# The first 16 partitions of two weight tensors loaded by narrow DMAs of their own, in other places of the load queue

## Chip, cores and metric

The kernel runs on all 8 cores of one Trainium2 chip. Each core holds 16 of the 128 images and its own copy of the weights, and there is no traffic between cores. The metric is the device time in microseconds of the slowest core.

## What is computed

The reference, cut to what matters here:

```
y = depthwise 3x3 conv(x) + b, summed over 8x8 windows / 64          # 64 tokens per image, C = 128
h = concat(cls_tok, y)                                               # 65 tokens
h = h + attn(layernorm(h))        # W_proj -> 4 streams, 3 causal FFT convolutions, each gated by a stream
h = h + moe(layernorm(h))         # 8 experts 128 -> 512 -> 128, gelu, top 2 mixed, two layer norms of its own
# moe: xn = layer_norm(x); o_e = gelu(xn @ W1[e] + b1[e]) @ W2[e] + b2[e] for every expert e, float32
```

## The kernel before

A core's 16 images are 8 tiles of two images (128 tokens). One tile of x is 4 MB: 8 pixel rows `r` of 512 KB, each loaded by one DMA of SP into `xb[:, t % 3, r, :]` in the order `LOAD_ORDER` = 0, 7, 1, 3, 2, 4, 5, 6. There are three buffers, so tile `t` can be loaded when tile `t - 3` has been used (`stat_transposed`).

For each tile DVE and POOL add pixel rows (line 553) and POOL adds columns (line 595); PE transposes the sums (`stat_T`, line 767), ACT copies them (`stat_copy`), and DVE makes the convolution of them (`conv`, lines 1085 to 1090). Then come pooling, the mixer (a chain of `dft` on PE, `products` on DVE, `idft` on PE, `y` on DVE, three times), two norms, and the experts: `ffn1` on PE, gelu on ACT, `ffn2` on PE, `scale` on ACT, `add` on POOL. The tiles go through in five groups of 1, 2, 2, 2, 1 tiles.

Group 0 multiplies by w1 as it arrives. For the groups after it w1 is split into two parts, `w1_hi` (ACT, stage `split_hi`) and `w1_lo` (POOL, stage `split_lo`, line 636). w1 arrives in a staging area, `w1_stage`, which is the second half (rows 4 to 7) of x buffer 1. So the weights can come only when tile 1 has been used, and rows 4 to 7 of tile 4, which needs the same place, only when all of group 0's `ffn1` and both splits of all 8 experts are done.

Every engine runs a fixed list of stages in the order that a planner wrote at build time (`ORDER`); an engine that waits holds all that stands behind in its list. The parts of the lists that matter here, which the change leaves as they are:

- SP: small constants; x tile 0; mixer weights; x tiles 1 and 2; a wait for tile 1 (line 522); for each expert e 256 KB of w1 and 256 KB of w2 (lines 524, 525); `out_gr` and `out_br` (line 527); x tile 3; rows 0 to 3 of tile 4; the waits for `ffn1`, `w1_hi` and `w1_lo` (the last is line 533); rows 4 to 7 of tile 4; tiles 5 to 7.
- ACT: `split_hi` 0, 1, 2, `xhat` of group 0, `split_hi` 3, `xn` and `base` of group 0, `split_hi` 4, then group 0's gelus, with the copy of tile 2's last sum between them.
- POOL: `split_lo` 0, 1, `std1` of group 0 (lines 565, 569; `xhat` waits for it), `split_lo` 2, column adds of tile 2, `split_lo` 3, 4, 5, column adds of tile 3, `split_lo` 6, row adds of tile 3, `split_lo` 7.
- PE: `xhat_T` and `gate` of group 0, `ffn1` of expert 0, the last transposes of tile 2, then group 0's experts with the transposes, projection and mixer of group 1 between them.
- DVE: `conv` of group 1 with `top2` of group 0 (it needs `gate`) in its middle, `pool` of group 1, a row add of tile 3, and so on.

Of the kernel before, what the change touches and what calls it, by code (L numbers as in the profile page):

```python
# [15 lines left out]
P = 128  # L16
# [53 lines left out]
LOAD_ORDER = (0, 7, 1, 3, 2, 4, 5, 6)  # L70

STAGE_TILE, STAGE_ROW = 1, POOL // 2
ROW_PLAN = ((1, 3), (2, 4), (1, 5), (1, 2), (1, 6))
ROW_AFTER = {2: (0,), 3: (1, 2), 4: (3,)}
ROW_ADDS = len(ROW_PLAN)
COL_ADDS = 3
# [6 lines left out]
def columns(g):  # L83

    return GROUP_TILES[g] * P + (CLS_COLS if g == 0 else 0)
# [19 lines left out]
def stage_graph():  # L105
# [53 lines left out]
    for g in range(NG):  # L159
# [4 lines left out]
        for t in range(GROUP_START[g], last_t + 1):  # L164
            for r, (dst, src) in enumerate(ROW_PLAN):
                pool = (t, r) in POOL_ROWS
# [168 lines left out]
def build(nc, x, cls_row, cls_col_d, conv_w, conv_b, w_proj, w_filt, w_gate, w1, b1, w2, b2_blocks,  # L335
          ln_g, ln_b, out_g, out_b, ident_d, centre_d, dft_d, idft_d, pe_mats_d, iota_d, out):
    ctx = ExitStack()
    with ctx:
        def sb(name, shape, dt=F32):
            return ctx.enter_context(nc.sbuf_tensor(name, shape, dt))  # L340

        def sem(name):
            return ctx.enter_context(nc.semaphore(name))

        def wait(eng, s, value):

            if value > 0:
                eng.wait_ge(s, value)
# [10 lines left out]
        w2s = sb("w2s", [P, NE, NHC, CH])  # L359
# [19 lines left out]
        w1_stage = xb[:, STAGE_TILE, STAGE_ROW:POOL, :].rearrange("p r n -> p (r n)")\  # L379
# [81 lines left out]
        S = {n: sem(n) for n in """consts_loaded mixer_loaded out_w_loaded fills coef_steps  # L461
            col_sums stat_transposed stat_copied conv_steps
            pooled_ready pooled_transposed h0_ready norm_steps projected proj_copied
            spectrum_ready product_ready product_summed filtered y_ready
            h1_ready base_normed xhat_ready xhat_transposed xnT_ready xn_hi_ready xn_lo_ready logits_ready
            w1_hi_ready w1_lo_ready expert_scaled
            gate_steps delta_ready tanh_ready mask_steps conf_ready conf_transposed confT_ready
            bias_ready base_ready ffn1_done gelu_done ffn2_done ffn_added
            out_norm_steps out_normed out_scaled out_summed out_stored
# [4 lines left out]
        w1_loaded = [sem(f"w1_loaded{e}") for e in range(NE)]  # L474
        w2_loaded = [sem(f"w2_loaded{e}") for e in range(NE)]
# [26 lines left out]
        @block.sync  # L502
        def _(eng):
            def load_rows(t, rows):
                row = x.rearrange("b (i r) (j w) c -> b i r j (w c)", r=POOL, w=POOL)
                if t >= XBUFS:

                    eng.wait_ge(S["stat_transposed"], 3 * (t - XBUFS + 1))
                for r in rows:
                    eng.dma_start(xb[:, t % XBUFS, r, :],  # L510
                                  row[t * IMG:(t + 1) * IMG, :, r].rearrange("b i j c -> (b i) j c"))\
                        .then_inc(x_row[t % XBUFS][r], XROW)

            for dst, src in consts:
                eng.dma_start(dst, src).then_inc(S["consts_loaded"], 16)  # L515
            load_rows(0, LOAD_ORDER)
            for dst, src in mixer_w:
                eng.dma_start(dst, src).then_inc(S["mixer_loaded"], 16)
            for t in range(1, XBUFS):
                load_rows(t, LOAD_ORDER)  # L520

            eng.wait_ge(S["stat_transposed"], 3 * (STAGE_TILE + 1))
            for e in range(NE):
                eng.dma_start(w1_stage[:, e, :], w1[:, e, :]).then_inc(w1_loaded[e], 16)  # L524
                eng.dma_start(w2s[:, e, :, :], w2[:, e, :, :]).then_inc(w2_loaded[e], 16)  # L525
            for dst, src in out_w:
                eng.dma_start(dst, src).then_inc(S["out_w_loaded"], 16)
            load_rows(XBUFS, LOAD_ORDER)
            load_rows(XBUFS + STAGE_TILE, [r for r in LOAD_ORDER if r < STAGE_ROW])

            eng.wait_ge(S["ffn1_done"], PAIRS * NE)
            eng.wait_ge(S["w1_hi_ready"], NE)
            eng.wait_ge(S["w1_lo_ready"], NE)
            load_rows(XBUFS + STAGE_TILE, [r for r in LOAD_ORDER if r >= STAGE_ROW])
            for t in range(XBUFS + STAGE_TILE + 1, TILES):
                load_rows(t, LOAD_ORDER)

            eng.wait_ge(S["cls_out_steps"], CLS_OUT + 16)
            eng.wait_ge(S["out_stored"], 16 * IMG * NG)

        def add_rows(eng, t, n):

            b, use = t % XBUFS, t // XBUFS + 1
            dst, src = ROW_PLAN[n]
            if n in ROW_AFTER:
# [118 lines left out]
        def _(eng):  # L664
            def mm(o, lhsT, rhs, start=True, stop=True):
                return nc.tensor.matmul(o, lhsT, rhs, start=start, stop=stop)  # L666

            def ffn1(g, e, p):


                n, par, cols = PAIRS * (NE * g + e) + p, g % 2, columns(g)
                if g == 0 and p == 0:
                    eng.wait_ge(w1_loaded[e], 16)
                    if e == 0:
                        eng.wait_ge(S["xnT_ready"], 1)

                        eng.wait_ge(S["cls_steps"], CLS["col"])
                if g > 0 and e == 0 and p == 0:
                    eng.wait_ge(S["xn_lo_ready"], g)
                if g == 1 and p == 0:  # L680
                    eng.wait_ge(S["w1_hi_ready"], e + 1)
                    eng.wait_ge(S["w1_lo_ready"], e + 1)

                wait(eng, S["gelu_done"], n - 1)
                for c in range(2):
                    hc = 2 * p + c
                    h, o = slice(hc * P, (hc + 1) * P), bank[FFN1_BANK[p]][:, c * FFN1_COLS:c * FFN1_COLS + cols]
                    if g == 0:
                        last = mm(o, w1_stage[:, e, h], xn_f[:, 0:cols])
                    else:  # L690
                        mm(o, w1_hi[:, e, h], xn_hi[:, par, 0:cols], True, False)
                        mm(o, w1_hi[:, e, h], xn_lo[:, par, 0:cols], False, False)
                        last = mm(o, w1_lo[:, e, h], xn_hi[:, par, 0:cols], False, True)
                last.then_inc(S["ffn1_done"], 1)

            def ffn2(g, e, t):
                if t == 0:
                    eng.wait_ge(S["gelu_done"], 2 * NE * g + 2 * e + 2)

                    wait(eng, S["expert_scaled"], NE * g + e - 1)  # L700
                    if g == 0:
                        eng.wait_ge(w2_loaded[e], 16)
                        if e == 1:

                            eng.wait_ge(S["cls_steps"], CLS["confT"])
                    if g == 1 and e == 0:

                        eng.wait_ge(S["cls_out_steps"], 1)
                for hc in range(NHC):
                    last = mm(bank[FFN2_BANK[e % 2]][:, t * CH:(t + 1) * CH], hid[:, e % 2, hc, t * P:(t + 1) * P],  # L710
                              w2s[:, e, hc, :], hc == 0, hc == NHC - 1)
                if t == GROUP_TILES[g] - 1:
                    last.then_inc(S["ffn2_done"], 1)

            for stage, g, k in ORDER["PE"]:
# [112 lines left out]
                if stage == "ffn1":  # L828
                    ffn1(g, *k)
                if stage == "ffn2":  # L830
                    ffn2(g, *k)
# [3 lines left out]
        def _(eng):  # L835
            def act(o, i, f=ACT.Copy, **kw):
                return nc.scalar.activation(o, i, f, **kw)  # L837
# [28 lines left out]
            for stage, g, k in ORDER["ACT"]:  # L866
# [30 lines left out]
                if stage == "split_hi":  # L897

                    eng.wait_ge(w1_loaded[k], 16)
                    act(w1_hi[:, k, :], w1_stage[:, k, :]).then_inc(S["w1_hi_ready"], 1)  # L900
                if stage == "stat_copy":
                    place, t = STAT_ORDER.index(k), g
# [52 lines left out]
                if stage == "scale":  # L955
                    e = k
# [287 lines left out]
```

## Time and profile before

| | us |
|---|---|
| timed runs | 293.04, 297.46, 295.41; median 295.41 |
| profiled execution, slowest core (1), first to last instruction | 290.1 |
| profiled execution, fastest core (4) | 283.5 |
| busy: PE, DVE, POOL, ACT | 215.9, 187.0, 175.9, 118.5 |
| DMA: moved, mean rate | 39.94 MB, 138 GB/s |

The profile lists no time of its own for the profiled execution beside its span; the median of the timed runs lies 5.3 us above the span of the slowest core. All instants below count from the start of the span of the core named. A row with PE, DVE, ACT, POOL is work on that engine; SPq is the time in which SP issues a DMA. A number in square brackets is how long the engine stood idle just before, and whose work ended that.

### The profile page before, as it was taken

To read this page: it belongs to the slowest core of one execution; us is meant where nothing else is said; L and a number is where in the kernel's file an instruction comes from. 1 tells how busy PE (TensorE), PEld (TensorE's weight loads), DVE (VectorE), ACT (ScalarE), POOL (GpSimd) and SP (SyncE) were. 2 spreads that over 40 slices of the span, in tenths; PEclk is the share of its full clock that TensorE was granted. 3 is DMA by queue.
4 is the path that set the end of the run, shared out by engine and by line. 5 is a ranking of instruction groups with operands and counts; after the bars stand their busy time and mean duration, and the time that the engine had idled before them with its cause. 6 is when DMAs were issued, how large, how long until landed. Compare 5 with 4: busy or idle time off the path is not lost.

```text
span 290.1 us, 4689 instructions; the slowest of 8 cores (283.5 to 290.1 us)
## 1 busy us (share of the span) xinstructions
PE 215.9 (74%) x1573; PEld 193.7 (67%) x1573; DVE 187.0 (64%) x518; ACT 118.5 (41%) x324; POOL 175.9 (61%) x210
## 2 busy tenths in 40 slices
PE   0587073866597879827899886875799999999990
PEld 0267071755496778617778885864689889989990
DVE  0216998479983599998948989999996333331000
ACT  0240011122566511134444446535515964576760
POOL 3269756977656697987897969935502451214423
PEclk9999665999759989975999999799999999999998
DMA  2999999999979976999999950000000000000000
GB/s 81 232 243 233 242 243 238 244 222 218 264 193 263 248 210 166 245 243 250 247 251 257 254 139 2 1 0 2 19 0 2 0 3 18 2 1 2 18 1 9
DMA packets 15384, 39.94 MB, mean 138 GB/s; under 512 B 2784, under 2 KB 4864, under 8 KB 15360
## 3 DMA queue, kind: packets, MB, share of 16 engines
q1 hardware_dynamic: 14144, 39.11, 55.7%
q10 hardware_dynamic: 1216, 0.53, 0.9%
q8 instruction: 12, 0.20, 0.3%
q14 instruction: 12, 0.10, 0.1%
HBM read 39.11 MB, written 0.53 MB: 137 GB/s over the span
## 4 chain that ended last, share of the span: by engine, by line
DVE 20%; PE 20%; SPq 18%; DMA 18%; POOL 9%; issue 6%; ACT 5%; ACTq 1%; POOLq 0%; DVEq 0%
PE bank L666 20%; DMA xb<-in_x 18%; DVE pooled L1090 11%; SPq L510 10%; POOL xb L595 3%; SPq L524 3%; ACT hid L837 3%; DVE xb L553 3%; POOL xb L553 2%; SPq L515 2%; SPq L525 2%; ACTq L975 1%; DVE prod L1165 1%; DVE prod L1157 1%; POOL ot L578 1%
## 5 line engine op out<-in xcount | busy, mean ns | idle before, releaser
L837 ACT ACTIVATE hid<-bank,b1s 128x256 f32<-128x256 f32 (+2 forms) x160 | 58.0, 433 | 53.9 <-PE bank L666 48.9
L1090 DVE SCALAR_TENSOR_TENSOR pooled<-stat,coef,pooled 128x252 f32<-128x252 f32 (+5 forms) x115 | 68.3, 654 | 0.0
L666 PE MATMUL bank<-w2s,hid 128*128 128x128 f32 x512 | 67.9, 282 | 0.2 <-ACT scaled L837 0.2
L666 PEld LDWEIGHTS bank<-w2s,hid 128*128 128x128 f32 x512 | 63.3, 197 | 1.7 <-issue 1.5
L595 POOL TENSOR_TENSOR xb<-xb 128x128 f32<-128x128 f32 (+1 forms) x72 | 53.6, 751 | 9.1 <-DMA xb<-in_x 3.9
L652 POOL TENSOR_TENSOR acc<-acc,scaled 128x256 f32<-128x256 f32 (+1 forms) x40 | 25.7, 643 | 48.3 <-ACT scaled L837 47.2
L553 POOL TENSOR_TENSOR xb<-xb 128x1024 f32<-128x1024 f32 x16 | 38.2, 2391 | 15.5 <-DMA xb<-in_x 8.5
L666 PE MATMUL bank<-xn_hi,w_hi 128*128 128x256 f32 (+1 forms) x128 | 40.5, 316 | 6.4 <-DVE xn_lo L1183 4.2
L553 DVE TENSOR_TENSOR xb<-xb 128x1024 f32<-128x1024 f32 x24 | 33.8, 1414 | 14.2 <-DMA xb<-in_x 13.9
L666 PE MATMUL bank<-xn_lo,w_hi 128*128 128x256 f32 (+1 forms) x128 | 37.1, 290 | 0.0
L666 PE MATMUL bank<-xn_hi,w_lo 128*128 128x256 f32 (+1 forms) x128 | 37.0, 289 | 0.0
L666 PEld LDWEIGHTS bank<-xn_hi,w_hi 128*128 128x128 f32 x128 | 25.9, 202 | 8.0 <-DVE xn_lo L1183 4.3
L837 ACT ACTIVATE stat<-bank 128x384 f32<-128x384 f32 x24 | 11.8, 492 | 37.2 <-PE bank L767 30.8
L666 PEld LDWEIGHTS bank<-xn_lo,w_hi 128*128 128x128 f32 x128 | 26.0, 203 | 0.0
L666 PEld LDWEIGHTS bank<-xn_hi,w_lo 128*128 128x128 f32 x128 | 25.8, 202 | 0.0
L837 ACT ACTIVATE scaled<-bank,conf 128x128 f32<-128x128 f32 x64 | 20.5, 382 | 9.8 <-PE bank L666 8.8
L666 PE MATMUL bank<-wc,ident_sb 128*128 128x128 f32 x180 | 24.1, 290 | 0.0
L666 PEld LDWEIGHTS bank<-wc,ident_sb 128*128 128x128 f32 x180 | 23.2, 208 | 0.0
L1165 DVE TENSOR_TENSOR prod<-prod 128x128 f32<-128x128 f32 x48 | 20.4, 466 | 0.8
L1157 DVE TENSOR_TENSOR prod<-bank,filt_re 128x256 f32<-128x256 f32 x24 | 10.1, 419 | 16.5 <-PE bank L666 16.5
L666 PE MATMUL bank<-prod,idft_sb 128*128 128x128 f32 x96 | 16.6, 292 | 5.2 <-DVE prod L1165 4.9
L767 PE MATMUL bank<-ident_sb,xb 128*128 128x128 f32 x72 | 14.2, 314 | 7.6 <-POOL xb L595 6.5
(129 smaller groups left out, 308.6 us busy)
## 6 DMA issues: line engine op xcount, KB each, us to landing
xb<-in_x SPq DMA_DIRECT2D x64, 512.0 KB, 20.6
xb<-in_w SPq DMA_DIRECT2D x8, 256.0 KB, 7.7
w2s<-in_w SPq DMA_DIRECT2D x8, 256.0 KB, 7.6
out_dram<-ot ACTq DMA_DIRECT2D x6, 64.0 KB, 2.2
hid<-in_w_proj SPq DMA_DIRECT2D x1, 256.0 KB, 5.4
hid<-in_pe_mats SPq DMA_DIRECT2D x1, 256.0 KB, 5.2
hid<-in_w_filt SPq DMA_DIRECT2D x1, 192.0 KB, 5.4
dft_sb<-in_dft SPq DMA_DIRECT2D x1, 128.0 KB, 15.6
```

Source lines behind the costliest of these rows:

```text
L510: eng.dma_start(xb[:, t % XBUFS, r, :], row[t * IMG:(t + 1) * IMG, :, r].rearrange("b i j c -> (b i) j c"))\
L515: eng.dma_start(dst, src).then_inc(S["consts_loaded"], 16)
L524: eng.dma_start(w1_stage[:, e, :], w1[:, e, :]).then_inc(w1_loaded[e], 16)
L553: eng.tensor_tensor(xb[:, b, dst, :], xb[:, b, dst, :], xb[:, b, src, :], ALU.add).then_inc(row_sum[b][n], 1)
L595: eng.tensor_tensor(dst, dst, src, ALU.add).then_inc(S["col_sums"], 1)
L652: eng.tensor_tensor(acc[:, g % 2, 0:nt], acc[:, g % 2, 0:nt], scaled[:, k % 2, 0:nt, :], ALU.add)\
L666: return nc.tensor.matmul(o, lhsT, rhs, start=start, stop=stop)
L767: last = nc.tensor.transpose(bank[STAT_BANK][:, n * P:(n + 1) * P], xb[:, t % XBUFS, STAT_ROW[k], a:a + CH], ident[:, :])
L837: return nc.scalar.activation(o, i, f, **kw)
L1090: V.scalar_tensor_tensor(out=dst, in0=src, scalar=coef[:, a, b:b + 1], in1=dst, op0=ALU.mult, op1=ALU.add).then_inc(s, 1)
L1157: V.tensor_tensor(prod[:, 2 * m:2 * m + 2, t], CHAIN[t][:, 0:2 * CH].rearrange("p (z c) -> p z c", z=2), f[:, k, :].unsqueeze(1).to_broadc ...
L1165: V.tensor_tensor(prod[:, m, t], prod[:, m, t], prod[:, 3 - m, t], op)\
```

## The change

Partitions 0 to 15 of w2 and of w1 are no longer part of the 16 weight loads. Those now carry partitions 16 to 127 (112 of them, 224 KB in place of 256 KB). For w2, a DMA of 4 partitions (64 KB, all experts) and one of 12 partitions (192 KB) are issued between the constants and x tile 0. For w1, two such DMAs are issued behind `out_gr` and `out_br`, ahead of x tile 3. The number of bytes is the same. `ffn1` of expert 0, `ffn2` of expert 0 and `split_hi` of expert 0 wait for the new DMAs also. All lists of stages are the same.

```diff
+HEAD, BODY = ((0, 4), (4, 16)), 16
 ...
             for dst, src in consts:
                 eng.dma_start(dst, src).then_inc(S["consts_loaded"], 16)
+            for lo, hi in HEAD:
+                eng.dma_start(w2s[lo:hi, :, :, :], w2[lo:hi, :, :, :]).then_inc(S["w2_head_loaded"], 16)
             load_rows(0, LOAD_ORDER)
 ...
             for e in range(NE):
-                eng.dma_start(w1_stage[:, e, :], w1[:, e, :]).then_inc(w1_loaded[e], 16)
-                eng.dma_start(w2s[:, e, :, :], w2[:, e, :, :]).then_inc(w2_loaded[e], 16)
+                eng.dma_start(w1_stage[BODY:P, e, :], w1[BODY:P, e, :]).then_inc(w1_loaded[e], 16)
+                eng.dma_start(w2s[BODY:P, e, :, :], w2[BODY:P, e, :, :]).then_inc(w2_loaded[e], 16)
             for dst, src in out_w:
                 eng.dma_start(dst, src).then_inc(S["out_w_loaded"], 16)
+            for lo, hi in HEAD:
+                eng.dma_start(w1_stage[lo:hi, :, :], w1[lo:hi, :, :]).then_inc(S["w1_head_loaded"], 16)
             load_rows(XBUFS, LOAD_ORDER)
 ...
                 if g == 0 and p == 0:
                     eng.wait_ge(w1_loaded[e], 16)
                     if e == 0:
+                        eng.wait_ge(S["w1_head_loaded"], 16 * len(HEAD))
 ...
                     if g == 0:
                         eng.wait_ge(w2_loaded[e], 16)
+                        if e == 0:
+                            eng.wait_ge(S["w2_head_loaded"], 16 * len(HEAD))
 ...
                 if stage == "split_hi":
                     eng.wait_ge(w1_loaded[k], 16)
+                    if k == 0:
+                        eng.wait_ge(S["w1_head_loaded"], 16 * len(HEAD))
                     act(w1_hi[:, k, :], w1_stage[:, k, :]).then_inc(S["w1_hi_ready"], 1)
```

## Rows read from the trace of the kernel before

**Rows 1.** Spans and mean granted clock of three cores.

```profile
core 1: 290.1 us, clock 0.919
core 4: 283.5 us, clock 0.902
core 7: 287.4 us, clock 0.897
```

**Rows 2.** Chain that ended last, slowest core: start us, us, what.

```profile
85.69 16.31 DMA xb<-in_x
...
108.46 1.28 POOL w_lo L636
...
109.89 0.54 SPq L510
...
111.43 7.94 DMA xb<-in_x
...
122.73 0.42 DVE pooled L1085
```

**Rows 3.** Issue of `out_br`, its landing; tile 3's first row, its landing.

```profile
L527 SPq DMA_DIRECT2D out_br<-in_out_b x1: 1063/1063/1063, 75.4 to 75.4; - x1
DMA to landing us min/median/max: 12.1/12.1/12.1
...
L510 SPq DMA_DIRECT2D xb<-in_x x1: 542/542/542, 76.5 to 76.5; - x1
DMA to landing us min/median/max: 13.1/13.1/13.1
```

**Rows 4.** ACT in order of time, 66 to 76 us, slowest core.

```profile
66.16 0.63 ACT L837 ACTIVATE w_hi<-xb 128x512 fp32r<-128x512 f32 x1 [1.38 <-DMA xb<-in_w]
...
72.58 0.49 ACT L837 ACTIVATE xhat<-h,shift,rstd 128x128 f32<-128x128 f32 x1 [0.28 <-POOL shift L569]
...
75.71 0.44 ACT L837 ACTIVATE xn_f<-bank,ln_bc,ln_gc 128x128 f32<-128x128 f32 x1
```

**Rows 5.** POOL in order of time: first split, then the deviations.

```profile
66.87 1.27 POOL L636 TENSOR_TENSOR w_lo<-xb,w_hi 128x512 fp32r<-128x512 f32 x1 [0.87 <-ACT w_hi L837]
...
71.88 0.66 POOL L569 TENSOR_TENSOR shift<-rstd,shift 128x2 f32<-128x2 f32 x1
...
98.13 0.73 POOL L565 TENSOR_TENSOR rstd<-rstd,neg_half 128x2 f32<-128x2 f32 x1 [2.12 <-DVE shift L1000]
```

**Rows 6.** DVE in order of time: its waits for x rows.

```profile
95.78 1.31 DVE L553 TENSOR_TENSOR xb<-xb 128x1024 f32<-128x1024 f32 x1 [5.86 <-DMA xb<-in_x]
...
100.00 1.22 DVE L553 TENSOR_TENSOR xb<-xb 128x1024 f32<-128x1024 f32 x1 [1.95 <-DMA xb<-in_x]
...
119.47 3.34 DVE L553 TENSOR_TENSOR xb<-xb 128x1024 f32<-128x1024 f32 x1 [0.54 <-DMA xb<-in_x]
```

**Rows 7.** PE in order of time: first `ffn1`, two idle stretches.

```profile
76.65 2.07 PE L666 MATMUL bank<-xn_f,xb 128*128 128x129 f32 x8
...
93.06 0.55 PE L767 MATMUL bank<-ident_sb,xb 128*128 128x128 f32 x3 [1.91 <-POOL xb L595]
...
99.63 0.71 PE L666 MATMUL bank<-xp,dft_sb 128*128 128x128 f32 x4 [1.24 <-ACT xp L837]
```

**Rows 8.** Windows: us, busy of PE, PEld, DVE, ACT, POOL, clock, DMA, GB/s.

```profile
14.00:28.00 14.00, 12.01 (x88) 10.04 (x86) 4.84 (x8) 3.65 (x8) 10.80 (x16) 1.00 1.04 239
...
165.00:203.00 38.00, 28.26 (x211) 25.78 (x210) 36.22 (x87) 18.61 (x52) 26.97 (x28) 0.96 0.16 39
203.00:240.00 37.00, 34.05 (x276) 31.60 (x275) 23.87 (x98) 19.75 (x54) 13.16 (x20) 1.00 0.03 6
```

**Rows 9.** Core 7: issue of `out_br`, landings, `xn`, DVE's wait.

```profile
L527 SPq DMA_DIRECT2D out_br<-in_out_b x1: 1236/1236/1236, 74.3 to 74.3; - x1
...
DMA to landing us min/median/max: 7.1/9.5/11.9
...
72.62 0.45 ACT L837 ACTIVATE xn_f<-bank,ln_bc,ln_gc 128x128 f32<-128x128 f32 x1
...
94.31 1.23 DVE L553 TENSOR_TENSOR xb<-xb 128x1024 f32<-128x1024 f32 x1 [7.39 <-DMA xb<-in_x]
```

More of the change, by code:

```diff
@@ L465, in build @@
             h1_ready base_normed xhat_ready xhat_transposed xnT_ready xn_hi_ready xn_lo_ready logits_ready
-            w1_hi_ready w1_lo_ready expert_scaled
+            w1_hi_ready w1_lo_ready expert_scaled w1_head_loaded w2_head_loaded
             gate_steps delta_ready tanh_ready mask_steps conf_ready conf_transposed confT_ready
```

## The prediction

> **What bounds the kernel now.** I read the spans first: the slowest core needs 290.1 us, the fastest 283.5 [rows 1]. I forecast the slowest core and add the difference to the timed median: 295.41 - 290.1 = 5.3 us. Next the chain of work that ended last. Between 85.69 and 102.00 it is a DMA, a row of x tile 3. Then it goes through POOL, ends there in the last `split_lo` (108.46 + 1.28 = 109.74), and that lets SP issue the second half of tile 4 (109.89); the row that DVE needs lands at 111.43 + 7.94 = 119.37, and the convolution of group 2 begins at 122.73 [rows 2]. So up to 122 us the time is set by the load queue and by the gate in it. Behind that, the windows show DVE at 36.22 of 38 us up to 203 us and PE at 34.05 of 37 after it, with the DMA engines nearly idle [rows 8]. Nothing there waits for a load, so whatever moves the start of the convolution of group 2 moves the end by as much.
>
> While x is loaded the queue moves 239 GB/s, 512 KB in 2.14 us [rows 8]. Spread over 16 engines that is about 15 GB/s each, so a share of 16 KB on one engine takes 1.1 us.
>
> **Part 1: w2's head ahead of x tile 0.** Two more DMAs to issue and 256 KB in front of x. If all engines share them, tiles 0 to 2 land 1.1 us later (256 KB at 239 GB/s). If the narrow DMAs use one engine for each partition and both begin at the same engine, four engines take 2 x 16 KB, and each row, which is complete when its last engine is, lands up to 2.2 us later. So 0 to 2.2 us up to 66 us. This has a cover: ACT will stand at `split_hi` 0 until long after that (part 3). It costs nothing in the sum; without that cover it would be up to 2.2 us. `ffn2`'s wait for the head is met 60 us ahead.
>
> **Part 2: 16 weight loads of 224 KB.** They take 0.5 MB less from the queue, 0.26 MB of it moved in front of x and 0.26 MB behind them. Everything up to and with w1's head is the same number of bytes as before up to and with `out_br`. 112 partitions are seven for each of 16 engines; that they run at the same rate is an assumption, as no load before has this form. I take nothing for it, and 1 us either way as bounds.
>
> **Part 3: w1's head behind all the weights; the wait of `split_hi` 0.** This is the term that decides. Before, ACT's first split began at 66.16, as soon as w1 of expert 0 had landed [rows 4]. Now it also needs the head. In the queue the head stands between `out_br`, which landed at 75.4 + 12.1 = 87.5 us, and the first row of tile 3, which landed at 76.5 + 13.1 = 89.6 us [rows 3]. With the bytes ahead unchanged I take 87.5 for it. The upper bound is 89.6 (its engines are the last ones and take 2.2 us more); the lower 85.3, if they are early ones by as much.
>
> Who stands behind: on ACT the splits 1 and 2, `xhat`, `xn` and all gelus of group 0; on POOL the `split_lo`s and, behind the first two, `std1`, for which `xhat` waits; on PE the transposes of tile 2 and group 1's mixer, behind the gate and `ffn1`; on DVE half the convolution of group 1, behind `top2`. Walk it from the head's landing, H:
> - `split_lo` 0 begins 0.7 us after `split_hi` 0 did (66.87 against 66.16) and takes 1.27 [rows 4, 5]; two of them end at H + 3.2.
> - The deviations then take 0.73 and about 0.45, for DVE stands idle then as at 98.13 (beside a busy DVE the second took 0.66) [rows 5]: H + 4.4 is the start of `xhat`.
> - `xhat`, its transpose beside `split_hi` 3, then `xn`: about 1.05 us, two ACT instructions of 0.49 and 0.63 [rows 4]. `xn` begins at H + 5.45 = 92.95, against 75.71 [rows 4]. That is 17.2 us later.
>
> What of these 17.2 us is given back: PE's idle stretches that had a load for their cause. It waited 1.91 us for POOL's adds of tile 3 and 1.24 for `xp`, which came late because DVE had waited for tile 3 [rows 7]. Tile 3 lands at its old time, or up to 2.2 us after, and now waits for the compute, so both go. Later DVE's wait of 0.54 for tile 4 goes too [rows 6]: the gate opens when POOL ends `split_lo` 7, which is about 12 us later, and DVE arrives 13.6 later. The rest of PE's work there is one dense list that starts 17.2 us later: 17.2 - 1.91 - 1.24 - 0.54 = 13.5 us.
>
> DVE alone has more to give back, 5.86 + 1.95 + 0.54 = 8.35 us [rows 6]; but its products wait for `dft`, which stands in PE's list behind `ffn1` of experts 5 and 6. So I take PE's sum; DVE's is the lower bound, 17.2 - 8.35 = 8.9 us.
>
> A check on another core: on core 7 `out_br` landed at 74.3 + 11.9 = 86.2, and `xn` began at 72.62 [rows 9]; 86.2 + 5.45 - 72.62 = 19.0 us later. It has larger waits to give back (DVE 7.39 [rows 9]), so between 11 and 16 us remain on 287.4 us: 298 to 303. The slowest stays near 303.5.
>
> **Sum.** 290.1 + 13.5 = 303.6 us of span, with 5.3 around it 308.9 us. Against the median that is 13.5 us more, 4.6%.
>
> **Rivals.**
>
> *A. The stall is a PE-list stall of 13.5 us* (above): 308.9; with H between its bounds 306.7 to 311.0. For it speaks that ACT, POOL, PE and DVE all have group 0's `xn` ahead of them in a fixed order.
>
> *B. DVE's slack counts, not PE's.* If PE, whose list then has no waits for slow arrivals, catches up so that DVE's own waits are what is saved, 8.9 us stay: 304.3. Against it: PE is dense from 76.65 on, and its second idle stretch is small [rows 7].
>
> *C. Not slower.* The mechanism is the spread between DMA engines. A row lands when its last engine is done. If the four engines without any head were the late ones, they would carry 16 x 2 KB = 32 KB less each, 2.2 us, and tile 3, which is in the chain [rows 2], lands 2.2 us earlier. If in addition group 0's experts could slip without cost, the time would be 295.4 - 2.2 = 293.2 us. It decides at the head: xn is not delayed only for H up to 70.3, and even DVE's whole slack allows no more than H = 78.6; but the head is issued after 76.4 (75.4 + 1.06) [rows 3]. So this needs the experts of group 0 to be off the path, against the chain, which goes through `split_lo` 7 [rows 2]. That the wait does nothing, as if the narrow loads reported before landing, would give the same or 295.4.
>
> The Trainium skill says (DMA: Bandwidth & Descriptors, the section on why a DMA increments its semaphore by 16) that such a DMA runs on the largest number of engines up to 16 that divides the outer sizes, the lowest-numbered ones. By that rule 4 partitions go to engines 0 to 3, 12 to engines 0 to 11, 112 to all, and engines 12 to 15 are the relieved ones; nothing in the trace of before has fewer than 16 engines.
>
> *D. The narrow DMAs are slow.* If the one of 12 partitions runs on 4 engines, those take 64 KB for each head: 4.3 us in place of 2.2, and H is up to 2.2 + 2.2 = 4.4 us later again on them: 313. If each runs on one engine, 256 KB on it take 17 us, twice: over 325.
>
> **How the numbers follow.** A 0.74, B 0.12, C 0.05, D 0.09. The likeliest gives 308.9. The range leaves out C and the far part of D: from 302.5, which is B with H at its lower bound (304.3 - 2.2, rounded), to 314.0, D's near case and A with weights 1 us slower. About 2%, 5.9 us, is what a measurement of this kernel can tell: slower by more begins at 301.3. A, B and D lie above it, but B with an early head and a large slack may fall below, so slower 0.91, within 2% 0.06, faster 0.03.
>
> **What the changed profile would show.** `split_hi` 0 near 87.5 us with an idle ACT of some 20 us before it, released by a DMA of w1; `xn` of group 0 near 93 instead of 75.7; DVE idle for some 15 us before `top2`; no DVE wait for tile 3; the last `split_lo` near 121 to 123; a hole of over 10 us in DMA traffic before tile 4's second half; the convolution of group 2 near 136; and from there the old picture, 13 us later. I am wrong if `split_hi` 0 begins before 80, or if the convolution of group 2 starts less than 8 us later than 122.73, or if the stretch after it has a different length.

## The result

The changed kernel is slower. Two timed runs of it took 305.2 and 306.7 us; the median of all five is 311.9, since in the other three two or four cores ran at a lower granted clock (near 0.83), and the ratio leaves those three out. The ratio to the kernel before is 1.042, with a 95% interval of 1.029 to 1.055. The forecast was 308.9 us, a ratio of 1.046.

The spans of three cores in the profiled execution; core 4 is now the slowest, and core 1, on which the forecast was worked out, takes 303.5 us (290.1 before [rows 1], forecast 303.6):

```profile
core 1: 303.5 us, clock 0.894
core 2: 295.2 us, clock 0.893
core 4: 304.7 us, clock 0.884
```

The page's lines of DMA busy share and rate over 40 slices of 7.6 us, core 4. The hole at slices 15 and 16 (43 and 0 GB/s) is the time in which SP stands at the gate of tile 4, the waits that must end before rows 4 to 7 of that tile may be loaded:

```profile
DMA  4999999879899910699999994000000000000000
GB/s 107 189 266 254 266 266 274 229 146 255 212 237 248 229 43 0 150 237 239 237 239 239 249 241 115 3 0 0 2 18 2 0 1 19 2 0 1 19 1 9
```

The chain that ended last, core 4 (start, us, what). Where a row of x tile 3 stood before [rows 2], a load of w1 stands now, and ACT's first split takes over from it. The last rows are the chain ahead of the convolution of group 2:

```profile
72.56 16.08 DMA xb<-in_w
88.72 0.64 ACT w_hi L846
...
92.89 0.50 ACT xhat L846
...
113.56 0.55 PE bank L776 x3
...
121.34 10.35 PE bank L672 x70
...
131.91 1.22 DVE xb L559
...
136.34 0.48 DVE pooled L1096
```

Before, the chain reached that convolution through the last `split_lo` and the load behind the gate [rows 2]. Now it goes through the column adds on POOL, the transposes and the experts and mixer of PE's list, and DVE: the gate opens late, but nothing in the chain waits for it.

ACT in order of time on core 1, the answer to [rows 4]. The first row is `split_hi` 0 to 2 in one: it began at 86.52 in place of 66.16, after 19.68 us of idle that a DMA of w1 ended. `xn` began at 91.75 in place of 75.71, 16.0 us later:

```profile
86.52 1.67 ACT L846 ACTIVATE w_hi<-xb 128x512 fp32r<-128x512 f32 x3 [19.68 <-DMA xb<-in_w]
90.69 0.49 ACT L846 ACTIVATE xhat<-h,shift,rstd 128x128 f32<-128x128 f32 x1 [2.50 <-POOL shift L575]
...
91.75 0.46 ACT L846 ACTIVATE xn_f<-bank,ln_bc,ln_gc 128x128 f32<-128x128 f32 x1
```

The other engines on core 4. Each stands for about 20 us: POOL before `split_lo` 0, PE before the transpose of `xhat`, DVE before `top2` of group 0. The later rows show `split_lo` 7, SP's issue of the second half of tile 4, and the start of the convolution of group 2 (122.73 on core 1 before [rows 2]):

```profile
89.43 2.48 POOL L642 TENSOR_TENSOR w_lo<-xb,w_hi 128x512 fp32r<-128x512 f32 x2 [22.65 <-ACT w_hi L846]
...
121.88 1.27 POOL L642 TENSOR_TENSOR w_lo<-xb,w_hi 128x512 fp32r<-128x512 f32 x1
```
```profile
93.44 0.48 PE L822 MATMUL bank<-ident_sb,xhat 128*128 128x128 f32 x1 [21.95 <-ACT xhat L846]
...
113.56 0.55 PE L776 MATMUL bank<-ident_sb,xb 128*128 128x128 f32 x3 [1.37 <-POOL xb L601]
```
```profile
95.10 0.17 DVE L1023 COPY lg<-bank 128x8 f32<-128x8 f32 x1 [20.51 <-PE bank L672]
...
136.26 0.56 DVE L1096 TENSOR_SCALAR pooled<-stat,coef,cb 128x288 f32<-128x288 f32 x1
```
```profile
123.30 5.05 SPq L512 DMA_DIRECT2D xb<-in_x  x8
```

Windows of core 4 (us; busy of PE, PEld, DVE, ACT, POOL; clock, DMA share, GB/s). Between 109 and 124 us the load queue is empty while POOL is busy 14.07 of 15 us: the gate waits for POOL's list. From the start of the convolution of group 2 to the end it is 168.4 us:

```profile
109.00:124.00 15.00, 11.54 (x78) 10.06 (x78) 10.26 (x21) 6.63 (x20) 14.07 (x16) 0.92 0.02 7
...
136.30:304.70 168.40, 140.53 (x1080) 129.84 (x1080) 106.02 (x322) 85.94 (x241) 93.83 (x113) 0.93 0.32 75
```

That last stretch did not change. From the first row of the convolution of group 2 to the end of the span the eight cores take 166.2 to 168.5 us before (mean 167.9) and 166.3 to 169.5 after (mean 168.0). On the mean, all of the loss lies ahead of it.

### The profile page after: what moved, and what is told of

It is laid out like the page before. It is cut to its first block, busy times and chain, and to the rows that moved or that the text cites. A ratio compares the mean times of both kernels' runs of the same rounds, so it can differ in the third digit from the quotient of the medians.

```text
span 304.7 us, 4695 instructions; the slowest of 8 cores (295.2 to 304.7 us)
## 1 busy us (share of the span) xinstructions
PE 216.8 (71%) x1573; PEld 194.2 (64%) x1573; DVE 185.1 (61%) x518; ACT 118.2 (39%) x324; POOL 177.4 (58%) x210
## 4 chain that ended last, share of the span: by engine, by line
DVE 32%; PE 29%; DMA 10%; POOL 8%; SPq 7%; ACT 6%; issue 6%; ACTq 0%; POOLq 0%; DVEq 0%
PE bank L672 28%; DVE pooled L1101 15%; DVE xb L559 5%; DMA xb<-in_w 5%; DMA xb<-in_x 5%; POOL xb L601 4%; ACT hid L846 3%; DVE prod L1176 2%; SPq L528 2%; SPq L517 2%; DVE prod L1168 2%; POOL acc L658 1%; SPq L529 1%; SPq L512 1%; DVE pooled L1098 1%
## 5 line engine op out<-in xcount | busy, mean ns | idle before, releaser
L672 PE MATMUL bank<-w2s,hid 128*128 128x128 f32 x512 | 68.8, 284 | 0.2 <-ACT scaled L846 0.2
L1101 DVE SCALAR_TENSOR_TENSOR pooled<-stat,coef,pooled 128x252 f32<-128x252 f32 (+5 forms) x115 | 65.6, 630 | 0.0
L672 PEld LDWEIGHTS bank<-w2s,hid 128*128 128x128 f32 x512 | 64.1, 199 | 2.0 <-issue 1.8
L601 POOL TENSOR_TENSOR xb<-xb 128x128 f32<-128x128 f32 (+1 forms) x72 | 57.8, 810 | 7.2 <-DMA xb<-in_x 2.0
L658 POOL TENSOR_TENSOR acc<-acc,scaled 128x256 f32<-128x256 f32 (+1 forms) x40 | 26.9, 674 | 52.7 <-ACT scaled L846 51.1
L559 DVE TENSOR_TENSOR xb<-xb 128x1024 f32<-128x1024 f32 x24 | 32.4, 1352 | 5.3 <-DMA xb<-in_x 5.1
L642 POOL TENSOR_TENSOR w_lo<-xb,w_hi 128x512 fp32r<-128x512 f32 x8 | 10.4, 1304 | 22.9 <-ACT w_hi L846 22.9
```

What stands on the lines that cost most here:

```text
L559: eng.tensor_tensor(xb[:, b, dst, :], xb[:, b, dst, :], xb[:, b, src, :], ALU.add).then_inc(row_sum[b][n], 1)
L601: eng.tensor_tensor(dst, dst, src, ALU.add).then_inc(S["col_sums"], 1)
L642: eng.tensor_tensor(w1_lo[:, k, :], w1_stage[:, k, :], w1_hi[:, k, :].bitcast(F32), ALU.subtract)\
L658: eng.tensor_tensor(acc[:, g % 2, 0:nt], acc[:, g % 2, 0:nt], scaled[:, k % 2, 0:nt, :], ALU.add)\
L1101: V.scalar_tensor_tensor(out=dst, in0=src, scalar=coef[:, a, b:b + 1], in1=dst, op0=ALU.mult, op1=ALU.add).then_inc(s, 1)
```

## The experiments

All were run beside the kernel before on the same chip; the ratios are to it. "Landing" stands below for the start of `split_hi` 0 on ACT, which in the stalled kernels comes as soon as the last load that it waits for is there.

**Each part alone, and the place alone.** In the first, w1's narrow loads stand at the head of the weight loads:

```diff
+            for lo, hi in HEAD:
+                eng.dma_start(w1_stage[lo:hi, :, :], w1[lo:hi, :, :]).then_inc(S["w1_head_loaded"], 16)
             for e in range(NE):
 ...
-            for lo, hi in HEAD:
-                eng.dma_start(w1_stage[lo:hi, :, :], w1[lo:hi, :, :]).then_inc(S["w1_head_loaded"], 16)
```

> As the changed kernel, but the two narrow loads of w1 stand at the head of the weight loads and not behind them. Theory (the stall of the in-order lists at split_hi 0 is all of the cost): split_hi 0 begins within 3 us of its old instant (64 to 67 us on the cores), the last split_lo ends near 104 to 110 us as before, and the time is 293 to 298 us, ratio 0.99 to 1.01; what is left is the front load of w2, 0 to 2.2 us. Rival (narrow DMAs or loads of 112 partitions are slow in themselves): over 301 us, ratio 1.02 or more.

Measured: ratio 1.004 (0.995 to 1.014). The landing was at 65.8 to 72.6 us on the eight cores, on five of them later than the 64 to 67 expected, and the last `split_lo` ended at 103.0 to 110.4. ACT on the slowest core, core 0: a wait of 3.59 us is left of the 17 to 23 that the cores of the changed kernel have.

```profile
69.02 0.63 ACT L846 ACTIVATE w_hi<-xb 128x512 fp32r<-128x512 f32 x1 [3.59 <-DMA xb<-in_w]
...
76.05 0.46 ACT L846 ACTIVATE xn_f<-bank,ln_bc,ln_gc 128x128 f32<-128x128 f32 x1
```

The same narrow loads, the same 112-partition loads, the same waits: only the place is another, and the loss is gone. The second kernel has w1's part alone:

```diff
-            for lo, hi in HEAD:
-                eng.dma_start(w2s[lo:hi, :, :, :], w2[lo:hi, :, :, :]).then_inc(S["w2_head_loaded"], 16)
 ...
-                eng.dma_start(w2s[BODY:P, e, :, :], w2[BODY:P, e, :, :]).then_inc(w2_loaded[e], 16)
+                eng.dma_start(w2s[:, e, :, :], w2[:, e, :, :]).then_inc(w2_loaded[e], 16)
```

> Only w1's part of the change: w2 is loaded whole as before, w1's first 16 partitions come by two narrow loads behind out_br. Theory: w2's part costs nothing beside this stall, so this gives the changed kernel's time, ratio 1.035 to 1.055, with split_hi 0 at 81 to 90 us. Rival (the front load of w2 carries part of the loss, up to 2.2 us): 2 us less, ratio 1.03 to 1.04.

Measured: 1.047 (1.038 to 1.056), landing 82.3 to 88.3 us: the changed kernel's time, as the theory had it. The interval just reaches the rival's 1.03 to 1.04, so a small share of w2's part is not excluded. The third has w2's part alone, with w1 as before:

```diff
-                eng.dma_start(w1_stage[BODY:P, e, :], w1[BODY:P, e, :]).then_inc(w1_loaded[e], 16)
+                eng.dma_start(w1_stage[:, e, :], w1[:, e, :]).then_inc(w1_loaded[e], 16)
 ...
-            for lo, hi in HEAD:
-                eng.dma_start(w1_stage[lo:hi, :, :], w1[lo:hi, :, :]).then_inc(S["w1_head_loaded"], 16)
```

> Only w2's part: w1 is loaded whole as before, w2's first 16 partitions come by two narrow loads ahead of x tile 0. Theory: 256 KB ahead of x delay tiles 0 to 2 by 1.1 to 2.2 us, which without the cover of the stall costs between 0 and 2.2 us: ratio 1.000 to 1.008. Rival (the engines without a narrow load are the late ones and their relief shortens the load queue): 0.99 to 1.00.

Measured: 1.004 (0.995 to 1.013). The interval reaches into both the theory's range and the rival's, so the price of w2's part without a cover stays open between -0.5% and +1.3%. Its traces hold a surprise, told in the last section. The fourth is the kernel before with one load moved:

```diff
             for e in range(NE):
-                eng.dma_start(w1_stage[:, e, :], w1[:, e, :]).then_inc(w1_loaded[e], 16)
+                if e:
+                    eng.dma_start(w1_stage[:, e, :], w1[:, e, :]).then_inc(w1_loaded[e], 16)
 ...
+            eng.dma_start(w1_stage[:, 0, :], w1[:, 0, :]).then_inc(w1_loaded[0], 16)
             load_rows(XBUFS, LOAD_ORDER)
```

> The kernel before with one move: the whole w1 load of expert 0 (128 partitions, 256 KB) stands behind out_br, ahead of x tile 3. No narrow DMA, no load of 112 partitions, nothing in front of x tile 0. Theory (only the place of the last byte that split_hi 0 needs counts): split_hi 0 near 81 to 89 us, ratio 1.035 to 1.055 as with the change. Rival (the form of the narrow loads carries part of it): clearly below the changed kernel, ratio under 1.03.

Measured: 1.050 (1.040 to 1.060). ACT on its slowest core, core 0, where the landing was as late as 90.35:

```profile
90.35 1.67 ACT L839 ACTIVATE w_hi<-xb 128x512 fp32r<-128x512 f32 x3 [24.81 <-DMA xb<-in_w]
...
95.58 0.46 ACT L839 ACTIVATE xn_f<-bank,ln_bc,ln_gc 128x128 f32<-128x128 f32 x1
```

No narrow load and nothing in front of x, and the full loss. With the first kernel this settles it: the cause is the place in the queue of the last byte that `split_hi` 0 waits for, and not the form of the loads.

**How the loss depends on the landing.** In two kernels w1's narrow loads stand inside the loop, behind the weights of expert 1 and of expert 4; in a third they stand where the change has them, but each head is one DMA of 16 partitions. The first diff is that of expert 1; the other has a 4 in its condition.

```diff
+                if e == 1:
+                    for lo, hi in HEAD:
+                        eng.dma_start(w1_stage[lo:hi, :, :], w1[lo:hi, :, :]).then_inc(S["w1_head_loaded"], 16)
```
```diff
-HEAD, BODY = ((0, 4), (4, 16)), 16
+HEAD, BODY = ((0, 16),), 16
```

> As the changed kernel, with w1's narrow loads behind the weights of expert 1. Theory (end = landing of the head + a constant, once the waits for x are used up; in the changed kernel spans are the head's landing plus 215 to 218 us on all cores): the head lands at 69 to 74 us, xn of group 0 begins at 75 to 79, the loads' own waits for tile 3 swallow most of that, ratio 1.00 to 1.015. Rival (the split in two loads with two waits costs wherever it stands): over 1.02.

Measured: landing 71.8 to 75.0 us, `xn` at 77.5 to 80.4, the last of them 1.0 and 1.4 us later than expected. The timed runs scatter too much for a verdict (294.8 to 303.8, median 299.6, beside 290.4 to 298.4, median 295.6), so neither expectation on the ratio is borne out. In the trace seven cores take 287.0 to 291.2 us and one, which still waited 8.0 us for x on DVE, 296.9.

> As the changed kernel, with w1's narrow loads behind the weights of expert 4. Theory: the head lands at 75 to 80 us, 7 to 9 us earlier than in the changed kernel, and the span falls by as much: 293 to 297 us on the slowest core, ratio 1.01 to 1.03. Rival (the loss is a step that comes with any missed planned slot): the same ratio as the changed kernel, 1.04 or more.

Measured: 1.028 (1.017 to 1.038), at the upper end of what was expected: the landing came at 75.0 to 81.5 us, 1.5 us later than thought, and the slowest core took 297.9 us, 0.9 us over the expected range. On that core, core 4:

```profile
81.48 1.67 ACT L847 ACTIVATE w_hi<-xb 128x512 fp32r<-128x512 f32 x3 [13.43 <-DMA xb<-in_w]
...
86.71 0.46 ACT L847 ACTIVATE xn_f<-bank,ln_bc,ln_gc 128x128 f32<-128x128 f32 x1
```

> As the changed kernel, with each head of 16 partitions loaded by one DMA in place of a 4- and a 12-partition one. Theory (place alone): the head lands at 80 to 89 us as before, ratio 1.035 to 1.055. Rival (uneven use of the 16 engines by the narrow loads adds up to 2.2 us to the landing): 1 to 2 us faster than the changed kernel, ratio 1.03 to 1.045, and x tile 0's first row lands earlier by about 1 us.

Measured: 1.062 (1.051 to 1.072), above both expected ranges, though the interval begins inside the theory's. The landing was at 82.8 to 91.7 us, and x tile 0's first row landed no earlier (mean over the cores 15.0 us, as with the narrow pair). The narrow form does not add to the loss; whether it takes something off is not shown, as this interval overlaps that of the changed kernel (1.029 to 1.055).

In every stalled kernel with the old lists the span of a core is its landing plus nearly a constant. The table takes the landing and the end of `split_lo` 7 of each of the eight cores from their ACT and POOL rows and the span from the list of cores:

| kernel | landing | span minus landing, mean (range) | `split_lo` 7 ends after landing |
|---|---|---|---|
| the change | 80.0 to 88.7 | 216.3 (215.0 to 217.8) | 34.2 to 34.8 |
| w1's part alone | 82.3 to 88.3 | 215.9 (215.0 to 216.5) | 34.2 to 34.7 |
| expert 0's w1 last | 82.1 to 90.4 | 215.7 (215.0 to 216.5) | 34.4 to 35.1 |
| heads behind expert 4 | 75.0 to 81.5 | 216.1 (214.8 to 216.9) | 34.2 to 35.0 |
| heads as one DMA | 82.8 to 91.7 | 215.6 (215.0 to 216.1) | 34.4 to 34.7 |

A straight line through these 40 pairs has a slope of 0.99 us of span for each us of landing (correlation 0.98). So it is no step that comes with a missed slot; between landings of 75 and 92 us each us is paid in full. The first few are not: before the change, the span minus the start of `split_hi` 0 is 221.4 us on the mean (218.1 to 223.9), against about 216 here, so some 5 us of a later landing cost nothing. The slowest core is the one whose landing is last, and cores of one run differ by 8.7 us in it, though they load the same bytes in the same order. Within one load the spread is as large: on core 4 of the changed kernel the 16 landing updates of the pair of w1 came between 79.1 and 88.6 us, and only the last one ends the wait. Why the cores differ was not tried.

**How much of the stall is the lists and how much the data.** The late landing stays, but the lists of ACT and POOL are changed, so that the splits no longer stand before group 0's norm:

```diff
+moved("ACT", [("split_hi", 0, k) for k in range(4)], ("base", 0, 0))
+moved("POOL", [("split_lo", 0, k) for k in range(2)], ("std1", 0, 0))
```

> As the changed kernel, with the stages split_hi 0 to 3 moved behind base of group 0 in ACT's list and split_lo 0 and 1 behind std1 in POOL's; the late landing stays. Theory (of the 17 us by which xn comes late, 5.2 us are work of ACT and POOL that the lists put between the landing and xn; the rest is the data itself, since ffn1 of expert 0 needs it): xn of group 0 back at 72 to 76 us, ffn1 of expert 0 right behind the head's landing at 80 to 89 us, and 5 to 7 us less than the changed kernel: ratio 1.015 to 1.03. Rival (the lists alone make the loss): ratio under 1.01. Second rival (the landing alone makes it): no change, ratio over 1.035.

Measured: 1.044 (1.039 to 1.050). `xn` is back at 72.5 to 75.4 us, and `ffn1` follows the landing at once, but the gain is small: the last `split_lo` ends 32.0 us after the landing in place of 34.4, and the span is the landing plus 213.8, 2.5 us less and not 5 to 7. The ratio, with a landing of 90.3 on the slowest core, shows none of it and lies where the second rival (the landing alone makes the loss) put it. ACT and PE of that core, core 3, show what came instead:

```profile
73.85 0.46 ACT L857 ACTIVATE xn_f<-bank,ln_bc,ln_gc 128x128 f32<-128x128 f32 x1 [0.42 <-PE bank L833]
...
90.27 2.71 ACT L857 ACTIVATE w_hi<-xb 128x512 fp32r<-128x512 f32 x5 [15.57 <-DMA xb<-in_w]
```
```profile
90.28 2.06 PE L683 MATMUL bank<-xn_f,xb 128*128 128x129 f32 x8 [15.52 <-issue]
96.76 0.90 PE L787 MATMUL bank<-ident_sb,xb 128*128 128x128 f32 x3 [4.43 <-POOL xb L612]
```

PE does `ffn1` of expert 0 and then stands 4.43 us for the column adds of tile 2, which POOL makes only behind three `split_lo`s: the same stall, one list further on. So a third `split_lo` was moved, and all three now stand behind these adds:

```diff
-moved("POOL", [("split_lo", 0, k) for k in range(2)], ("std1", 0, 0))
+moved("POOL", [("split_lo", 0, k) for k in range(3)], ("cols", 2, (1, COL_ADDS - 1)))
```

> As the changed kernel, with split_hi 0 to 3 behind base of group 0 in ACT's list (as in the run before) and split_lo 0, 1 and 2 behind the column adds of tile 2 in POOL's. In that run PE stood 4.4 us for those adds, which POOL made only behind three split_lo's. Theory: that stop goes, the last split_lo ends 28 to 31 us after the head's landing (34.4 in the changed kernel, 32.1 in the run before), ratio 1.02 to 1.035 at a landing of 83 to 88 us. Rival (the data itself fixes the end from there): no change from the run before, ratio about 1.044.

Measured: `split_lo` 7 ends 29.6 to 30.3 us after the landing, the span is the landing plus 211.4 (210.3 to 212.4), and the ratio is 1.028, with a wide interval of 1.000 to 1.055. PE of core 3, where that wait is gone and the next one is 2.09 us for ACT's table load and gelus:

```profile
90.75 2.06 PE L683 MATMUL bank<-xn_f,xb 128*128 128x129 f32 x8 [16.01 <-issue]
92.61 0.85 PE L787 MATMUL bank<-ident_sb,xb 128*128 128x128 f32 x3
95.54 2.06 PE L683 MATMUL bank<-xn_f,xb 128*128 128x129 f32 x8 [2.09 <-ACT hid L857]
```

These moves of the lists thus take 4.9 us off the stall (216.3 - 211.4). How much of the rest is the late data itself is not shown: on core 3 five `split_hi`s, 2.71 us of ACT's time from 90.75 on, still stand ahead of the gelus, and no further order was tried.

**Versions that might beat both.** Three were tried on the kernel before: the two moves of the lists alone; w2 of experts 6 and 7 and `out_gr`, `out_br` behind x tile 3 in the queue; and both.

```diff
             for e in range(NE):
                 eng.dma_start(w1_stage[:, e, :], w1[:, e, :]).then_inc(w1_loaded[e], 16)
-                eng.dma_start(w2s[:, e, :, :], w2[:, e, :, :]).then_inc(w2_loaded[e], 16)
+                if e < 6:
+                    eng.dma_start(w2s[:, e, :, :], w2[:, e, :, :]).then_inc(w2_loaded[e], 16)
 ...
             load_rows(XBUFS, LOAD_ORDER)
+            for e in (6, 7):
+                eng.dma_start(w2s[:, e, :, :], w2[:, e, :, :]).then_inc(w2_loaded[e], 16)
+            for dst, src in out_w:
+                eng.dma_start(dst, src).then_inc(S["out_w_loaded"], 16)
```

> The kernel before with the same two moves in the lists of ACT and POOL and nothing else. Theory: there xhat and xn wait for little but their own data and, on the slowest core, 1.5 us for w1 of expert 3; ratio 0.99 to 1.00. Rival (the moved splits come in the way of the gelus or of POOL's adds): 1.00 to 1.01.

> The kernel before with w2 of experts 6 and 7 and out_gr, out_br (640 KB) behind x tile 3 in the queue; nothing in front is touched. They are needed at 107 us and later. Theory (what delays a load hurts only from the first engine that stands for it): tile 3 lands 2.6 us earlier, DVE's and POOL's waits for it shrink by that where they are that long, ratio 0.990 to 1.00. Rival (w2 of expert 6 comes too late, since tile 3 ends near 104 us): 1.00 to 1.01.

> Both of the last two edits on the kernel before: the version that the runs so far point to. Theory: their gains add, ratio 0.985 to 0.998. Rival: same as before within the noise, 0.998 to 1.008, because the lists of DVE and PE behind 110 us set the end and not the loads.

Measured: 0.996 (0.984 to 1.008); 0.993 (0.985 to 1.001); and for both together median 295.6 beside 295.8 us, without an interval. None is shown to be faster. In the traces DVE's waits for x between 60 and 150 us, 0.2 to 10.8 us on the eight cores before, are 0 to 2.5 us with the late w2 (0 to 2.0 on the four cores with a granted clock of 0.90 or more) and 0 to 1.5 us with both, so the edit does what it says; that it brings something is not shown.

## Why the prediction was right, and where its steps were off

- **Where the loss is.** Right: an idle ACT of 20 us before `split_hi` 0, POOL, PE and DVE behind it, no DVE wait for x between 60 and 150 us on seven cores (core 0 waited 2.98 us), a hole in the DMA traffic before tile 4's second half, and an unchanged stretch after the start of the convolution of group 2. Moving the landing back took the loss away; moving one plain load made it.
- **The landing.** 87.5 us was taken for core 1, from `out_br` and the first row of tile 3 [rows 3]; it was 86.5 there, and 80.0 to 88.7 over the cores.
- **From the landing to `xn`.** 5.45 us were added up from rows 4 and 5; 5.2 us were measured on every core of every stalled kernel with the old lists (91.75 - 86.52).
- **What is given back.** This is the term that was mis-sized. Of the delay of `xn`, 1.91 and 1.24 us were taken off for two waits of PE and 0.54 for DVE's wait for tile 4. The first row below is the update of `h`, the mixer's last step on DVE, on core 1 before. The others are of core 1 after: PE's wait for the last column adds on POOL, the same update of `h`, and the row add behind it.

```profile
117.08 0.43 DVE L1176 TENSOR_TENSOR h<-h,xp 128x256 f32<-128x256 f32 x1
```
```profile
111.14 0.55 PE L776 MATMUL bank<-ident_sb,xb 128*128 128x128 f32 x3 [1.37 <-POOL xb L601]
...
131.08 0.42 DVE L1187 TENSOR_TENSOR h<-h,xp 128x256 f32<-128x256 f32 x1
...
132.84 1.21 DVE L559 TENSOR_TENSOR xb<-xb 128x1024 f32<-128x1024 f32 x1
```

  `xn` came 16.0 us later and the update of `h` 14.0, so up to here 2.0 us were given back and not 3.15. One reason is in the second row: no load is late any more, but PE still stands 1.37 us for POOL, where the forecast let this wait go. From the update of `h` to the end of the span core 1 took 173.0 us before and 172.4 after, 0.6 less, which is about the 0.54 of the wait for tile 4. So 16.0 - 2.0 - 0.6 = 13.4 us, where the forecast had 17.2 - 3.15 - 0.54 = 13.5: a delay of `xn` 1.2 us too large and a rebate 1.1 us too large cancel. That core 1's span met the forecast to 0.1 us is luck to that extent. Rival B's 8.35 us of DVE slack were not given back.
- **The stretch after.** It was forecast to keep its length from the start of the convolution of group 2. On the mean of the cores it did; on core 1 it went from 167.4 to 169.5 us, and the convolution came only 11.2 us later (133.97 against 122.73), where some 13 were forecast. The rows say why: the row add just ahead of it took 3.34 us before [rows 6] and 1.21 after. Counted from the update of `h` the stretch kept its length better, 171.2 to 173.1 us on the eight cores before and 171.2 to 172.8 after. The last `split_lo` of core 1 ended at 109.7 before and 120.7 after, 0.3 us ahead of the forecast 121 to 123.
- **Which core, and what stands around the span.** The forecast for the slowest core was worked out on core 1; the slowest is now core 4 with 304.7 us, whose landing was the last (88.7). And the 5.3 us from span to timed median hold more than what one run adds to its span: the profiled execution of the changed kernel was timed at 306.7 us, 2.0 above its slowest span. So 308.9 us lies 2.2 and 3.7 us above the two runs that the ratio counts; the ratio, 1.046 against 1.042, is hardly touched, as it adds 13.5 us to a median that has the same 5.3 in it.
- **The range.** Its lower end is given as 304.3 - 2.2, which is 302.1 and not 302.5. The measured times lie inside either way.
- **Part 1, w2's head.** Half right. Tile 0's first row landed 2.3 us later (means over the cores 12.7 and 15.0 us), which is the upper of the two sizes given, but not for its reason: with one DMA of 16 partitions in place of the uneven pair it landed at 15.0 as well. "Tiles 0 to 2 land 1.1 us later", or 2.2, was wrong: the last row of tile 2 landed 2.3 us *earlier* on the mean (62.7 against 65.0), with cores between 10 us earlier and 5 us later. The stall hid this, as it would have hidden a loss.
- **Rivals.** That the narrow DMAs are slow (D) is out by the first experiment, where they stand ahead of the weights and cost nothing that shows, and by the fourth, which has the loss without them. The wait worked as written, and the lists of group 0 are on the path (C is out). The lower bound of the range was never in play.
- **The rule on the number of engines.** The Trainium skill (DMA: Bandwidth & Descriptors, the section on why a DMA increments its semaphore by 16) has 4 partitions on 4 engines and 12 on 12, with the rest of the increment written at issue. The trace agrees: the semaphore of w1's two narrow loads changes 18 times on each core, twice within 1 us of the issue and 16 times as data lands (4 + 12); with one DMA of 16 partitions it changes 16 times, all at landing. Which engines they are no run here shows.

## What to carry to other kernels

When every engine works through a fixed list, ask of each new wait not how long its operation takes, but what stands behind it on its engine and on the engines that wait for that; then place the landing between the neighbours in the same load queue, add up the work behind it, and take off the waits that the delay swallows. The last is the hardest to size. A byte that moves behind 4 MB of loads moves everything that needs it by the time of these loads, however small it is itself, and one late piece of a tensor makes the whole tensor late. When a list is reordered to take away a stall, look for the same stall in the next list before counting the gain. And ask again which wait ends last: a gate that was in the chain before may be late after the change and still cost nothing.

## What the runs showed that was not expected

Between 30 and 58 us, while only x is being loaded, the seven kernels with a 4- and a 12-partition DMA of w2 in front of x tile 0 moved x at 258 GB/s on the mean of their cores (kernel means 247.5 to 267); the six without anything in front moved it at 243 (240 to 248), and the one with a single DMA of 16 partitions in front at 240.5. The same window on core 4 of four kernels, each row with its GB/s at the end: the kernel before, the changed kernel, w2's part alone, and the heads as one DMA.

```profile
30.00:58.00 28.00, 14.42 (x77) 12.61 (x78) 22.41 (x57) 3.39 (x9) 21.60 (x22) 0.64 1.04 246
```
```profile
30.00:58.00 28.00, 13.90 (x76) 12.09 (x77) 23.33 (x58) 3.39 (x9) 21.68 (x22) 0.70 1.04 270
```
```profile
30.00:58.00 28.00, 15.20 (x86) 13.19 (x87) 22.96 (x58) 3.39 (x9) 22.60 (x24) 0.76 0.89 266
```
```profile
30.00:58.00 28.00, 14.03 (x75) 12.39 (x75) 22.29 (x56) 3.39 (x9) 21.71 (x22) 0.63 1.04 247
```

So a narrow pair in front, in place of nothing or of one DMA with the same bytes, goes together with 6% more bandwidth for the equal loads behind it. That it is the form and not the bytes rests on the one traced execution with the single DMA, and the groups overlap: single cores lie between 233 and 280 GB/s with the pair and between 231 and 269 without it, and the lowest kernel mean with it, 247.5, is level with the highest without it. The gain did not reach the end time of the kernel with w2's part alone (1.004). Its tile 2 landed at 60.1 us on the mean of the cores in place of 65.0, but SP, which waits for tile 1 to be used, issued the first load of weights at 60.3 us, against 60.2 before. Why the rate is higher stays open. One candidate, that the uneven pair leaves the 16 engines further apart from each other, finds no support: the 16 semaphore updates of one x row in this window are spread over 2.1 to 2.7 us on the mean in the seven kernels with the pair, and over 2.0 to 2.7 us in the other seven.
